# Routing chains on the vector engine, in two runs or in thirteen steps

## The chip, the cores and the metric

One core of a Trainium2 chip runs the whole program. The metric is the device time of one execution in microseconds. Five engines work side by side: TensorE (PE in the profile, its weight loads PEld), VectorE (DVE), ScalarE (ACT), GpSimd (POOL) and SyncE (SP), which issues most of the DMAs. They meet only at semaphores.

## The reference, cut to what matters

The input is 16 batches of 512 tokens with 512 features, in fp32. A layernorm, a cross-attention with 16 heads of 32 features and a gated residual come first. The second half is a mixture of experts with top-2 routing:

```python
x = x + tanh(g_xattn) * xattn(layernorm(x), ctx, ctx, ...)     # 16 heads, 512 x 512 scores
h = layernorm(x)
scores = softmax(h @ gate_w.T)                # 8 experts
top_scores, sel = top_k(scores, 2)            # ties go to the lower expert
# each token's row goes to its two experts, grouped by expert:
y = (silu(rows @ w1[e]) * (rows @ w3[e])) @ w2[e]
x = x + tanh(g_ffn) * sum over the two of (y * score)
```

## The kernel before, in words

The program has three stages, one after the other. `project_qkv` makes queries, keys and values. `attend_and_route` does the attention, the residual, the second layernorm and the routing. `run_experts` reads each expert's rows and multiplies. The change lies in the second stage alone.

That stage is one long sequence of slots. A slot is one head `h` (0 to 15) of a batch `b`, in four steps `kb` (0 to 3). We write a place as (h, kb) below. Every engine runs the same `slot(b, h)` sequence in its own order of instructions. Which work stands at which place is written out by hand: constants such as `PROJECT_AT` and `MASK_AT` name places, counted in steps from the batch's start (`divmod(59, KB)` is (14, 3)). Slot numbers b run from -1 to B+1, and the slots of number b also carry the later work on batch b-1.

In one step PE does two matmuls of the attention. L946 multiplies queries and keys into `smax_ps`, from which DVE takes the maximum over 512 columns (L795, into `m_cols`). `smax_ps` has two halves, so the matmul of step kb waits until the maximum of step kb-2 is out. L954 makes the scores again, with the maxima taken off, into `st_ps`, and ACT takes the exponential (L722). At step 3 PE adds eight matmuls of values (L989). At step 1 of every fourth head PE turns the maxima (L959).

Work on the batch before stands among these steps:

- At (0, 1), (4, 1), (8, 1) and (12, 1) DVE takes the reciprocal of the softmax sums of four heads (L802). SP stores it and loads it back spread over 128 partitions. At (1, 3), (5, 3), (9, 3) and (13, 3) POOL multiplies the heads' output by it (L681, `o_t`). ACT rounds it into `ot_hi`, and at (3, 0), (7, 0), (11, 0) and (15, 0) POOL makes the rest, `ot_lo` (L685).
- From (6, 3) on PE projects the output (L1007 to L1011). Its fourth part, at (7, 2), needs the `ot_lo` of (7, 0).
- At (1, ...) and (6, ...) POOL copies values into `v_ones` (L673).
- The gate's logits are ready at (14, 0). `route_scores` at (14, 1) takes off their maximum and ACT takes the exponential at (14, 2). At `MASK_AT`, (14, 3), DVE runs `route_mask`: nineteen small operations on 128x32 or 128x4 elements, nearly each waiting for the one before. They make the probabilities, the mask of the two best experts, and the weights and token numbers in the last columns of `xr`.
- At (0, 3) of the next slots PE counts ranks from the mask (L1042 to L1046) into `work_ps`. At (1, 1) DVE turns them into row numbers `slot_u` with eight operations (`route_slots`).
- POOL then sends the 128-row tiles of `xr` to their experts' rows with indirect DMAs (L697), eight a batch, one behind each of the slots h = 2 to 9 (`send_rows`).

POOL, like every engine, takes its instructions strictly in the order in which they are written.

## Time and profile before

| | us |
|---|---|
| median of three runs | 4614.2 |
| their range | 4613.18 to 4617.49 |
| profiled execution | 4608.01 |
| its span, first to last instruction | 4606.3 |
| PE busy in the span | 4392.1 |
| DVE, ACT, POOL busy | 2010.6, 1527.2, 696.3 |

The profiled execution is 6.2 us below the median of the runs, and 1.7 us of it lie outside the span. A row of a timeline gives the start, the length, the engine, the line, the operation with what it writes and reads, and in brackets the idle time ahead of it with what ended that. A number behind "x" counts the instructions that a row merges.

### The profile page before, as it was taken

The numbers are of one execution on the slowest core, as the hardware profiler recorded it, in microseconds if no ns is written. First come the engines' busy times: TensorE is split into PE (matmuls) and PEld (weight loads), VectorE is DVE, ScalarE is ACT, GpSimd is POOL, SyncE is SP. The second block draws the span as 40 slices with busy tenths as digits, with TensorE's granted clock in tenths as the row PEclk, the third lists the DMA queues.
The fourth block names the chain that finished last, engine by engine and source line by source line (L and its number), as shares of the span: only waits on it lengthen the run. The fifth ranks groups of instructions, "written<-read, shape, count | busy, mean of one in ns | idle before, by whom it ended". The sixth has DMA issues, their size and how long they took to land.

```text
span 4606.3 us, 73277 instructions
## 1 busy us (share of the span) xinstructions
PE 4392.1 (95%) x25418; PEld 3405.8 (74%) x25419; DVE 2010.6 (44%) x3935; ACT 1527.2 (33%) x2992; POOL 696.3 (15%) x542
## 2 busy tenths in 40 slices
PE   8999979999999999994999999999999999999999
PEld 7878834444444444442899999999999999999998
DVE  5555446666666666662323223233232232423322
ACT  2222224544444444441323223232232232323222
POOL 0000011222222222222102011102020020200100
PEclk9999979999999999996999999999999999999999
DMA  6666654544454455533212111213122131211111
GB/s 214 197 202 209 199 153 130 152 148 151 149 150 148 139 152 151 151 112 129 91 37 87 27 36 32 82 32 91 27 78 46 27 89 34 87 30 39 27 29 31
DMA packets 266601, 471.39 MB, mean 102 GB/s; under 512 B 47175, under 2 KB 67015, under 8 KB 266568
## 3 DMA queue, kind: packets, MB, share of 16 engines
q1 hardware_dynamic: 223528, 349.86, 25.9%
q0 software_dynamic: 43040, 121.13, 10.1%
q8 instruction: 16, 0.26, 0.0%
q14 instruction: 17, 0.14, 0.0%
HBM read 276.23 MB, written 176.82 MB: 98 GB/s over the span
## 4 chain that ended last, share of the span: by engine, by line
PE 52%; DMA 0%; DVE 0%; issue 0%; SPq 0%; ACT 0%; POOL 0%; ACTq 0%; POOLq 0%; DVEq 0%
PE up_ps L1365 11%; PE up_ps L1367 11%; PE up_ps L1366 11%; PE down_ps L1379 6%; PE down_ps L1381 6%; PE down_ps L1380 6%; PE turn_m_ps L1349 1%; DMA rows<-pad 0%; DMA xg<-rows 0%; DMA ident_m<-in_ident_dram 0%; POOL out_dram L1205 0%; DVE up_lo L1307 0%; ACT L1247 0%; ACT up_hi L1247 0%; SPq L1168 0%
## 5 line engine op out<-in xcount | busy, mean ns | idle before, releaser
L1365 PE MATMUL up_ps<-xt_hi,up_hi 128*128 128x256 f32 x4416 | 1237.4, 280 | 5.5 <-DVE up_lo L1307 5.5
L1367 PE MATMUL up_ps<-xt_lo,up_hi 128*128 128x256 f32 x4416 | 1233.0, 279 | 0.0
L1366 PE MATMUL up_ps<-xt_hi,up_lo 128*128 128x256 f32 x4416 | 1232.7, 279 | 0.0
L795 DVE TENSOR_REDUCE m_cols<-smax_ps 128x1 f32<-128x512 f32 x1024 | 671.9, 682 | 498.5 <-PE smax_ps L946 496.2
L1365 PEld LDWEIGHTS up_ps<-xt_hi,up_hi 128*128 128x128 f32 x4416 | 829.5, 188 | 9.1 <-issue 5.9
L1367 PEld LDWEIGHTS up_ps<-xt_lo,up_hi 128*128 128x128 f32 x4416 | 830.9, 188 | 0.0
L1366 PEld LDWEIGHTS up_ps<-xt_hi,up_lo 128*128 128x128 f32 x4416 | 826.7, 187 | 3.2
L722 ACT ACTIVATE p_exp<-st_ps 128x512 f32<-128x512 f32 x1024 | 593.0, 598 | 705.3 <-PE st_ps L954 694.4
L1326 DVE TENSOR_TENSOR h_raw<-gated_half,up_ps 128x256 f32<-128x256 f32 x552 | 232.2, 421 | 1119.3 <-ACT gated_half L1266 1119.2
L946 PE MATMUL smax_ps<-kst,qst 96*128 96x512 f32 x1024 | 477.8, 467 | 79.0 <-DVE m_cols L795 67.5
L1266 ACT ACTIVATE gated_half<-up_ps 128x256 f32<-128x256 f32 x552 | 211.5, 383 | 946.0 <-PE up_ps L1367 944.9
L1205 POOL DMA_INDIRECT out_dram<-y,id_u x138 | 214.4, 1554 | 2027.5 <-DVE y L1316 1988.8
L989 PE MATMUL pv_ps<-p_exp,v_ones 128*64 128x512 f32 x2048 | 516.6, 627 | 0.0
L946 PEld LDWEIGHTS smax_ps<-kst,qst 96*128 96x128 f32 x1024 | 197.5, 193 | 369.3 <-DVE m_cols L795 248.9
L1379 PE MATMUL down_ps<-down_hi,h_hi 128*128 128x512 f32 x1104 | 441.1, 400 | 0.0
L1381 PE MATMUL down_ps<-down_lo,h_hi 128*128 128x512 f32 x1104 | 435.2, 394 | 0.0
L1380 PE MATMUL down_ps<-down_hi,h_lo 128*128 128x512 f32 x1104 | 435.1, 394 | 0.0
L954 PE MATMUL st_ps<-qst,kst 97*128 97x512 f32 x1024 | 420.3, 411 | 5.5 <-ACT p_exp L722 4.5
L1266 ACT ACT_TABLE_LOAD x69 | 88.5, 1283 | 775.1 <-PE up_ps L1367 775.0
L1316 DVE TENSOR_SCALAR y<-down_ps,id_weight 128x512 f32<-128x512 f32 x140 | 104.3, 749 | 505.1 <-PE down_ps L1381 505.1
L989 PEld LDWEIGHTS pv_ps<-p_exp,v_ones 128*64 128x64 f32 x2048 | 128.3, 140 | 247.0 <-issue 237.1
L1321 DVE TENSOR_TENSOR h_lo<-h_raw,h_hi 128x256 fp32r<-128x256 f32 x552 | 281.0, 509 | 11.4 <-ACT h_hi L1261 0.4
(176 smaller groups left out, 5095.3 us busy)
## 6 DMA issues: line engine op xcount, KB each, us to landing
xg<-rows SPq DMA_DIRECT2D x70, 512.0 KB, 4.0
qst<-q_parts SPq DMA_DIRECT2D x128, 256.0 KB, 3.9
kst<-k_parts SPq DMA_DIRECT2D x128, 256.0 KB, 3.8
up_raw<-in_w_dram POOLq DMA_DIRECT2D x32, 1024.0 KB, 7.0
ctx_raw<-in_ctx_t_dram SPq DMA_DIRECT2D x16, 1024.0 KB, 6.8
x_tok<-in_x_dram SPq DMA_DIRECT2D x16, 1024.0 KB, 9.3
k_parts<-kst_hi SPq DMA_DIRECT2D x64, 256.0 KB, 6.2
k_parts<-kst_lo SPq DMA_DIRECT2D x64, 256.0 KB, 5.8
```

Of the source, the lines that this page charges most:

```text
L722: act.activation(p_exp[:, (h - 2) // 2 % 2, h % 2, kb, :], st_ps[:, kb % 2, :], ACT.Exp, scale=SCALE).then_inc(exp_done, 1)
L795: dve.tensor_reduce(m_cols[:, n % 2, KB * j + kb:KB * j + kb + 1], smax_ps[:, kb % 2, :], AX_X, ALU.max).then_inc(max_done, 1)
L946: pe.matmul(smax_ps[:, kb % 2, :], qst[0:SK, hf, blk], kst[0:SK, hf, :], start=True, stop=True).then_inc(smax_done, 1)
L954: pe.matmul(st_ps[:, kb % 2, :], kst[0:SK + 1, hw, blk], qst[0:SK + 1, hw, :], start=True, stop=True).then_inc(st_done, 1)
L989: last = pe.matmul(pv_ps[2 * HD * t:2 * HD * t + 2 * HD, :], v_ones[half][:, kb, hv + t, :], p_exp[:, par, t, kb, :], start=(kb == 0), sto ...
L1266: act.activation(gated_half[:, m % 2, :], up_ps[:, m % RING, 0, :], ACT.Silu).then_inc(silu_ready, 1)
L1365: pe.matmul(out, up_hi[:, w, k, cols], xt_hi[:, k, :], start=(k == 0), stop=False)
L1366: pe.matmul(out, up_lo[:, w, k, cols], xt_hi[:, k, :], start=False, stop=False)
L1367: last = pe.matmul(out, up_hi[:, w, k, cols], xt_lo[:, k, :], start=False, stop=(k == KT - 1))
L1379: pe.matmul(down_ps[:, t, :], h_hi[:, m, tok], down_hi[:, m, :], start=(m == 0), stop=False)
L1380: pe.matmul(down_ps[:, t, :], h_lo[:, m, tok], down_hi[:, m, :], start=False, stop=False)
L1381: last = pe.matmul(down_ps[:, t, :], h_hi[:, m, tok], down_lo[:, m, :], start=False, stop=(m == MB - 1))
```

## The change

Nothing that is computed changes. `route_mask` and `route_slots` become one function `route(b, i)` with thirteen steps of two or three operations. Step i stands behind the maximum of its own place: steps 0 to 8 at (14, 3), (15, 0) to (15, 3) and (0, 0) to (0, 3), steps 9 to 12 at (1, 3), (2, 0), (2, 1) and (2, 2). Ranks move from (0, 3) to (1, 1). POOL's eight sends move from one behind each slot h = 2 to 9 to two behind each slot h = 3 to 6. All engines run one more slot, h = 2, of number B+1.

```diff
@@ -485,6 +485,10 @@
                 return 0 <= H * b + h < H * B
             return True

+        def batch_in(b, late):
+
+            return not isinstance(b, int) or b - late <= B
+
         def past_first(b):

             return not isinstance(b, int) or b >= 2
@@ -513,9 +517,11 @@
         TURN_AT = [divmod(48 + k, KB) for k in range(KT)]
         X2T_AT = [divmod(48 + k, KB) for k in range(KT)]
         LOGITS_AT = divmod(53, KB)
-        TAKE_LOGITS_AT, TURN_LOGITS_AT, SCORES_AT, EXP_AT, MASK_AT = [divmod(55 + n, KB) for n in range(5)]
-
-        RANK_AT, SLOTS_AT = (0, 3), (1, 1)
+        TAKE_LOGITS_AT, TURN_LOGITS_AT, SCORES_AT, EXP_AT = [divmod(55 + n, KB) for n in range(4)]
+
+        MASK_STEPS, SLOT_STEPS = 9, 4
+        ROUTE_AT = [59 + i for i in range(MASK_STEPS)] + [59 + MASK_STEPS + 3 + i for i in range(SLOT_STEPS)]
+        RANK_AT = divmod(59 + MASK_STEPS + 1 - KB * H, KB)

         block = ctx.enter_context(nc.Block())

@@ -535,7 +541,7 @@
                 slot(B - 1, h)
             for h in range(H):
                 slot(B, h)
-            for h in range(2):
+            for h in range(3):
                 slot(B + 1, h)

         @block.sync
@@ -686,8 +692,9 @@
                     if (h, kb) == MOMENTS_AT and not first:
                         pool.wait_ge(var_eps2_ready, b)
                         pool.tensor_tensor(small[:, 7, :], small[:, 6, :], neg_half[:], ALU.pow).then_inc(rstd2_ready, 1)
-                if 2 <= h < 2 + 2 * TT and past_first(b):
-                    send_rows(b - 2, h - 2)
+                if 3 <= h < 3 + TT and past_first(b):
+                    send_rows(b - 2, 2 * (h - 3))
+                    send_rows(b - 2, 2 * (h - 3) + 1)

             def send_rows(c, n):

@@ -814,10 +821,10 @@
                             dve.tensor_copy(logits_t[:], work_ps).then_inc(logits_t_ready, 1)
                         if (h, kb) == SCORES_AT:
                             route_scores(b)
-                        if (h, kb) == MASK_AT:
-                            route_mask(b)
-                    if (h, kb) == SLOTS_AT and past_first(b):
-                        route_slots(b - 1)
+                    for i, at in enumerate(ROUTE_AT):
+                        late, at = divmod(at, KB * H)
+                        if (h, kb) == divmod(at, KB) and (past_first(b) if late else not first) and batch_in(b, late):
+                            route(b - late, i)
             def residual(b, t):

                 n = TT * (b - 1) + t + 1
@@ -855,71 +862,85 @@
-            def route_mask(b):
...
-            def route_slots(b):
...
+            def routed(b, n):
+
+                dve.wait_ge(route_step, RT_STEPS * (b - 1) + n)
...
+            def route(b, i):
+
+                prob = rt[:, 2]
+                if i == 0:
+                    dve.wait_ge(exp_gate_ready, b)
+                    dve.tensor_reduce(r4[:, 1], rt[:, 1], AX_X, ALU.add).then_inc(route_step, 1)
+                    routed(b, 2)
+                    dve.reciprocal(r4[:, 2], r4[:, 1]).then_inc(route_step, 1)
+                elif i == 1:
+                    routed(b, 3)
+                    dve.tensor_tensor(prob, rt[:, 1], wide(r4[:, 2]), ALU.mult).then_inc(route_step, 1)
+                    routed(b, 4)
+                    dve.tensor_reduce(r4[:, 3], prob, AX_X, ALU.max).then_inc(route_step, 1)
...
+                elif i == 4:
+                    routed(b, 9)
+                    dve.scalar_tensor_tensor(rt[:, 6], rt[:, 5], -2.0, prob, ALU.mult, ALU.add).then_inc(route_step, 1)
+                    routed(b, 10)
+                    dve.tensor_reduce(r4[:, 5], rt[:, 6], AX_X, ALU.max).then_inc(route_step, 1)
+                elif i == 5:
+                    routed(b, 11)
+                    dve.tensor_tensor(rt[:, 7], rt[:, 6], wide(r4[:, 5]), ALU.is_equal).then_inc(route_step, 1)
+                    routed(b, 12)
+                    dve.tensor_tensor(rt[:, 8], rt[:, 7], rev, ALU.mult).then_inc(route_step, 1)
...
+                elif i == 7:
+                    routed(b, 15)
+                    dve.tensor_tensor(rt[:, 10], rt[:, 5], rt[:, 9], ALU.add).then_inc(route_step, 1)
+                    routed(b, 16)
+                    dve.tensor_copy(mask[:], rt[:, 10]).then_inc(mask_ready, 1)
+                elif i == 8:
+                    pairs = xr[:, :, D:D + 2 * E].rearrange("p t (e c) -> p t e c", c=2)
+                    dve.scalar_tensor_tensor(pairs[:, :, :, 1], prob, gate[:, 1:2], rt[:, 10], ALU.mult, ALU.mult).then_inc(route_step, 1)
+                    dve.tensor_copy(pairs[:, :, :, 0], wide(tok_id[:])).then_inc(route_step, 1)
+                    routed(b, 18)
+                    dve.tensor_scalar(tok_id[:], tok_id[:], float(S), None, ALU.add).then_inc(route_step, 1)
+                elif i == 9:
+                    dve.wait_ge(ranked, b)
+                    ranks = work_ps[:, 0:TT * E].rearrange("p (t e) -> p t e", e=E)
+                    spread = carry[:].unsqueeze(1).to_broadcast([P, TT, E])
+                    dve.tensor_tensor(rt[:, 11], ranks, spread, ALU.add).then_inc(route_step, 1)
+                    routed(b, 20)
+                    dve.tensor_tensor(carry[:], carry[:], work_ps[:, TT * E:TT * E + E], ALU.add).then_inc(route_step, 1)
+                elif i == 10:
+                    dve.tensor_tensor(rt[:, 3], rt[:, 11], rt[:, 5], ALU.mult).then_inc(route_step, 1)
+                    dve.tensor_tensor(rt[:, 4], rt[:, 11], rt[:, 9], ALU.mult).then_inc(route_step, 1)
+                elif i == 11:
+                    routed(b, 23)
+                    dve.tensor_reduce(r4[:, 7], rt[:, 3], AX_X, ALU.add).then_inc(route_step, 1)
+                    dve.tensor_reduce(r4[:, 8], rt[:, 4], AX_X, ALU.add).then_inc(route_step, 1)
+                else:
+                    routed(b, 25)
+                    dve.tensor_copy(slot_u[:, 0], r4[:, 7]).then_inc(route_step, 1)
+                    routed(b, RT_STEPS)
+                    dve.tensor_copy(slot_u[:, 1], r4[:, 8]).then_inc(slots_ready, 1)
```

## Rows read from the trace of the kernel before

**Rows 1.** The profile page, section 1: busy time, share of the span, instructions.

```profile
PE 4392.1 (95%) x25418; PEld 3405.8 (74%) x25419; DVE 2010.6 (44%) x3935; ACT 1527.2 (33%) x2992; POOL 696.3 (15%) x542
```

**Rows 2.** PE's waits, 700 to 2080 us: total, times, longest.

```profile
PE smax_ps L946 <- DVE m_cols L795: 65.8, 29, 4.9
PE work_ps L1009 <- POOL ot_lo L685: 7.8, 12, 1.0
```

**Rows 3.** Timeline of PE: (15, 0) to (0, 1); (3, 0) to (4, 1).

```profile
1160.96 0.50 PE L946 MATMUL smax_ps<-kst,qst 96*128 96x512 f32 x1
...
1166.19 0.80 PE L946 MATMUL smax_ps<-kst,qst 96*128 96x512 f32 x1 [4.02 <-DVE m_cols L795]
...
1173.23 0.27 PE L959 MATMUL turn_ps<-cst,m_cols 128*16 128x128 f32 x1
...
1186.06 0.50 PE L946 MATMUL smax_ps<-kst,qst 96*128 96x512 f32 x1
...
1188.89 1.94 PE L989 MATMUL pv_ps<-p_exp,v_ones 128*64 128x512 f32 x8
...
1191.80 0.28 PE L959 MATMUL turn_ps<-cst,m_cols 128*16 128x128 f32 x1
```

**Rows 4.** Timeline of DVE from (14, 3) to (2, 3).

```profile
1159.80 0.17 DVE L883 TENSOR_REDUCE r<-rt 128x4 f32<-128x32 f32 x1
...
1161.42 1.09 DVE L891 TENSOR_TENSOR rt<-rt,r 128x32 f32<-128x32 f32 x1
...
1165.33 0.17 DVE L905 TENSOR_SCALAR tok_id<-tok_id 128x4 f32<-128x4 f32 x1
...
1173.95 0.93 DVE L802 RECIPROCAL recip<-sums 16x128 f32<-16x128 f32 x1
...
1182.18 2.57 DVE L795 TENSOR_REDUCE m_cols<-smax_ps 128x1 f32<-128x512 f32 x4 [0.97 <-PE smax_ps L946]
```

**Rows 5.** Windows: us, busy PE, PEld, DVE, ACT, POOL, granted clock, DMA, GB/s.

```profile
1166.00:1172.70 6.70, 6.50 (x14) 2.72 (x15) 2.12 (x4) 1.19 (x2) 0.00 (x0) 0.50 0.81 264
...
722.00:725.50 3.50, 3.27 (x8) 1.06 (x9) 0.69 (x1) 1.38 (x3) 0.18 (x1) 0.52 0.22 53
```

**Rows 6.** Timeline of PE: turns of the maxima at (12, 1) and (0, 1).

```profile
774.57 0.27 PE L959 MATMUL turn_ps<-cst,m_cols 128*16 128x128 f32 x1
...
801.82 0.27 PE L959 MATMUL turn_ps<-cst,m_cols 128*16 128x128 f32 x1
...
1146.39 0.28 PE L959 MATMUL turn_ps<-cst,m_cols 128*16 128x128 f32 x1
...
1984.86 0.27 PE L959 MATMUL turn_ps<-cst,m_cols 128*16 128x128 f32 x1
...
2010.36 0.27 PE L959 MATMUL turn_ps<-cst,m_cols 128*16 128x128 f32 x1
```

**Rows 7.** Groups of DVE: line, shapes, count, busy us, mean ns, idle.

```profile
L916 DVE TENSOR_TENSOR rt<-rt 128x32 f32<-128x32 f32 x16 | 2.9, 183 | 0.0
```

**Rows 8.** Timeline of POOL at (15, 0) and in slots 2 to 7.

```profile
1161.18 1.29 POOL L685 TENSOR_TENSOR ot_lo<-o_t,ot_hi 128x512 fp32r<-128x512 f32 x1 [0.74 <-ACT ot_hi L741]
...
1182.44 1.28 POOL L681 TENSOR_TENSOR o_t<-o_pack,recip_rows 128x512 f32<-128x512 f32 x1 [19.00 <-DMA o_pack<-staged]
...
1188.23 0.96 POOL L697 DMA_INDIRECT rows<-xr,slot_u  x1 [0.30 <-issue]
...
1206.12 0.99 POOL L697 DMA_INDIRECT rows<-xr,slot_u  x1 [0.17 <-issue]
1207.14 1.30 POOL L685 TENSOR_TENSOR ot_lo<-o_t,ot_hi 128x512 fp32r<-128x512 f32 x1
```

**Rows 9.** Timeline of PE: three waits.

```profile
721.37 0.50 PE L954 MATMUL st_ps<-qst,kst 97*128 97x512 f32 x1 [1.54 <-ACT p_exp L722]
...
1302.31 0.51 PE L1009 MATMUL work_ps<-wo_hi,ot_hi 128*128 128x512 f32 x1 [1.01 <-POOL ot_lo L685]
...
2123.00 0.80 PE L1009 MATMUL work_ps<-wo_hi,ot_hi 128*128 128x512 f32 x1 [13.49 <-POOL ot_lo L685]
```

More of the change, by code:

```diff
@@ L856, in wide @@
                 return ap.unsqueeze(2).to_broadcast([P, TT, E])
-            def step_of(b):
-                n = [0]
-                def step(ins):
-                    n[0] += 1
-                    ins.then_inc(route_step, 1)
-                def done():
-                    dve.wait_ge(route_step, RT_STEPS * (b - 1) + n[0])
-                return step, done, n
+            def routed(b, n):
+                dve.wait_ge(route_step, RT_STEPS * (b - 1) + n)
             def route_scores(b):
-                step, done, n = step_of(b)
@@ L871, in route_scores @@
                 dve.wait_ge(logits_turned, b)
                 logits = work_ps[:, 0:TT * E].rearrange("p (t e) -> p t e", e=E)
[L873 to L874 removed]
+                dve.tensor_reduce(r4[:, 0], logits, AX_X, ALU.max).then_inc(route_step, 1)
+                routed(b, 1)
                 dve.tensor_tensor(rt[:, 0], logits, wide(r4[:, 0]), ALU.subtract).then_inc(shifted_ready, 1)
[L876 to L906 removed]
@@ L908, in route_slots @@
-            def route_slots(b):
-                step, done, n = step_of(b)
-                n[0] = 19
-                dve.wait_ge(ranked, b)
-                ranks = work_ps[:, 0:TT * E].rearrange("p (t e) -> p t e", e=E)
-                spread = carry[:].unsqueeze(1).to_broadcast([P, TT, E])
-                step(dve.tensor_tensor(rt[:, 11], ranks, spread, ALU.add)); done()
-                step(dve.tensor_tensor(carry[:], carry[:], work_ps[:, TT * E:TT * E + E], ALU.add))
-                step(dve.tensor_tensor(rt[:, 3], rt[:, 11], rt[:, 5], ALU.mult))
-                step(dve.tensor_tensor(rt[:, 4], rt[:, 11], rt[:, 9], ALU.mult)); done()
-                step(dve.tensor_reduce(r4[:, 7], rt[:, 3], AX_X, ALU.add))
-                step(dve.tensor_reduce(r4[:, 8], rt[:, 4], AX_X, ALU.add)); done()
-                step(dve.tensor_copy(slot_u[:, 0], r4[:, 7])); done()
-                dve.tensor_copy(slot_u[:, 1], r4[:, 8]).then_inc(slots_ready, 1)
-                assert n[0] == RT_STEPS, n
+            def route(b, i):
+                prob = rt[:, 2]
+                if i == 0:
[8 more added lines that the diff above has]
+                    dve.tensor_reduce(r4[:, 3], prob, AX_X, ALU.max).then_inc(route_step, 1)
+                elif i == 2:
+                    routed(b, 5)
+                    dve.tensor_tensor(rt[:, 3], prob, wide(r4[:, 3]), ALU.is_equal).then_inc(route_step, 1)
+                    routed(b, 6)
+                    dve.tensor_tensor(rt[:, 4], rt[:, 3], rev, ALU.mult).then_inc(route_step, 1)
+                elif i == 3:
+                    routed(b, 7)
+                    dve.tensor_reduce(r4[:, 4], rt[:, 4], AX_X, ALU.max).then_inc(route_step, 1)
+                    routed(b, 8)
+                    dve.tensor_tensor(rt[:, 5], rt[:, 4], wide(r4[:, 4]), ALU.is_equal).then_inc(route_step, 1)
+                elif i == 4:
[8 more added lines that the diff above has]
+                    dve.tensor_tensor(rt[:, 8], rt[:, 7], rev, ALU.mult).then_inc(route_step, 1)
+                elif i == 6:
+                    routed(b, 13)
+                    dve.tensor_reduce(r4[:, 6], rt[:, 8], AX_X, ALU.max).then_inc(route_step, 1)
+                    routed(b, 14)
+                    dve.tensor_tensor(rt[:, 9], rt[:, 8], wide(r4[:, 6]), ALU.is_equal).then_inc(route_step, 1)
+                elif i == 7:
[28 more added lines that the diff above has]
+                    dve.tensor_copy(slot_u[:, 1], r4[:, 8]).then_inc(slots_ready, 1)
```

28 lines of the change are left out of this document (removed).

## The prediction

> **What bounds the kernel now.** Start with the page's busy times: PE works 95% of the span, DVE 44% [rows 1]. So only PE's path counts, and a cost on DVE or POOL is real where PE waits for it. PE's waits in the attention stage come next [rows 2]. Two lines matter. L946 waits 65.8 us for maxima, up to 4.9 us at a time. L1009 waits 7.8 us for POOL's `ot_lo`, never over 1.0 us.
>
> The timeline of PE shows where the first wait lies [rows 3]. It stands at (15, 2) and is 4.02 us long. DVE ran the routing chain then, from 1159.80 to 1165.5 us [rows 4]: 5.7 us for nineteen operations, behind which the maxima of (15, 0) and (15, 1) had to queue. Two things follow the wait. The granted clock is 0.50 for the next 6.7 us, so TensorE runs at 1.2 instead of 2.4 GHz [rows 5]. And only then the normal pace returns.
>
> **What the chain costs.** In this batch PE takes 1173.23 - 1160.96 = 12.27 us from (15, 0) to the turn at (0, 1). The same work in a plain stretch, (3, 0) to (4, 1), takes 1191.80 - 1186.06 = 5.74 us [rows 3]. The excess is 6.53 us, of which 4.0 are the wait and most of the rest is the low clock. To get the mean we take the stretch from the turn at (12, 1) to the one at (0, 1). It is 26.84 us in this batch [rows 3, 6], and 25.97 us in the mean of the fourteen slots 1 to 14, the first 27.25, the last 25.50 [rows 6]. So the mean excess is 6.53 - 0.87 = 5.66 us. Slot 15 has no further heads' maxima and slot 16 is the tail, so fourteen slots pay: **79.2 us**, the whole that the first run of steps can give back.
>
> **What the thirteen steps cost, part one: (14, 3) to (0, 3).** A step is two operations of about 0.22 us each, so 0.44 us on DVE. Whether PE feels it depends on kb. In a plain head PE issues its four steps in 1188.89 - 1186.06 = 2.8 us and the eight value matmuls in 1.9 us [rows 3]. The maximum of kb = 1 is needed at once, for kb = 3. The maxima of kb = 2 and 3 are needed only in the next head, 1.9 us later. So steps behind kb = 1, 2 and 3 are covered by the value matmuls, three of them 1.3 us in a head. Steps behind kb = 0 are not. That is (15, 0), where POOL's `ot_lo` and `v_ones` hold the multiply a little more (it takes about 0.5 us of PE), and (0, 0), 0.44 us. At (0, 1) the reciprocal of 0.93 us stands in the same head [rows 4]. With 0.9 us of steps behind it and 0.5 at (0, 3) the last maximum is about 0.2 us late. The ranks take about 0.4 us of PE at either place, and at (1, 1) some 0.3 of it fall into a wait that PE has anyway. Together 0.5 + 0.44 + 0.1 - 0.3 = about 0.7 us a slot, from 0.4 to 1.1: **9.8 us** for fourteen.
>
> **Part two: step 10 at (2, 0).** It is two multiplies of SBUF by SBUF, 183 ns in the mean each [rows 7], overlapping, and behind kb = 0. Alone it would cost PE 0.25 us. But POOL's `o_t` starts at 1182.44, 8.49 us behind the reciprocal at 1173.95 [rows 4, 8]. The maximum of (2, 0) starts 8.2 us behind it [rows 4] and lasts 0.65 us, in the changed kernel perhaps 0.3 us earlier. So the multiply comes just as POOL has begun, and POOL works 1.28 us. What then happens can be read in the chain of before: L891, the same kind of multiply, took 1.09 us instead of 0.19 and ended at 1162.51, and POOL's L685 ended at 1162.47 [rows 4, 8]. The old slot operations ran at (1, 1), where POOL was idle. I take 1.2 us a slot, between 0.25 (no collision) and 1.45 (the whole of `o_t` ahead).
>
> That rests on one operation here. The Trainium skill ("SBUF — State Buffer", section on SBUF's two separate sides) has a rule for it: DVE and GpSimd share a port pair under an exclusive lock, and an instruction of DVE with two SBUF inputs waits until a GpSimd instruction that reads SBUF is through. By the rule step 10 costs the 1.2 us and the net comes out as below. Without it step 10 would cost 0.25 us and leave the clock alone, 23 us less in all. The trace agrees with the rule at L891 (1.09 us); at (2, 0) no row of before shows it.
>
> Will the clock fall there? A wait of 1.54 us was followed by 3.5 us at 0.52, a wait of 1.01 us by a matmul of 0.51 us, which is full speed [rows 5, 9]. A wait of 1.2 us or a little more lies between. A low stretch of 3.5 us costs up to 1.7 us. I take 0.7 us, from 0 to 1.7. Part two: 1.9 us a slot, **26.6 us**, from 3.5 to 44.
>
> **Part three: two sends a slot.** This is the edit that looks free. POOL's order between `o_t` of (5, 3) and `ot_lo` of (7, 0) was: one send, `v_ones`, one send. It becomes: two sends, `v_ones`, two sends. A send right behind another takes 0.30 + 0.96 = 1.26 us of the queue [rows 8], so `ot_lo` is 2 x 1.26 = 2.52 us later. There is no slack for it: `ot_lo` started at 1207.14 right behind the send of 1206.12 + 0.99, so POOL's queue sets it, and PE's L1009 already waits for it in 12 slots, 7.8 us in all [rows 2]. PE waits 2.52 us longer, in fourteen slots (2 to 15, the ones with sends): 35.3 us. If `ot_lo` had slack this would be zero, but that the wait exists excludes it. Queued behind the waiting L1009 are the maxima's matmuls of (7, 3) and all that follows, so nothing of it is hidden. The wait is then about 0.6 + 2.5 = 3.1 us. Both a wait of 1.54 us and one of 4.02 us were followed by the low clock [rows 5, 9]. After 4.02 us the low stretch was 6.7 us, after 1.54 us 3.5 us, and part of it may pass within the wait. I take 1.3 us, from 0 to 2.5. Part three: 3.82 us a slot, **53.5 us**, from 35 to 70.
>
> **The rest.** In the tail `ot_lo` is again queued behind the sends, and PE waits 13.49 us for it [rows 9]. Here four sends instead of two lie ahead of it: **2.5 us**. The other moved steps have cover. Steps 11 and 12 stand behind kb = 1 and 2 of head 2, 0.8 us of DVE under 1.9 us of value matmuls. The mask is ready at (0, 2), long ahead of the ranks at (1, 1), and the row numbers at (2, 2) ahead of the first send. The sends themselves end at slot 6, long before DVE overwrites `xr` at (11, 1). SP's queue and its DMAs are not moved past anything. The additional slot of number B+1 is empty but for steps that stood one slot earlier; their operations are the same. All these: 0, within 2 us.
>
> **The sum.** 9.8 + 26.6 + 53.5 + 2.5 = 92.4 us are added and 79.2 us go, so +13.2 us. Against the profiled execution of 4608.0 us that is 4621.2 us. The median of the runs shown lies 6.2 us above it, so the forecast for it is **4627 us**.
>
> **The rivals.**
>
> 1. *Faster, by a light step 10 and a clock that stays up.* If `o_t` and step 10 miss each other, and a wait of 3.1 us at L1009 leaves the clock at full, then 9.8 + 3.5 + 35.3 + 2.5 = 51.1 us stand against 79.2: 28 us faster, 4586 us. For it speaks that PE's matmuls around (7, 2) are denser than at the chain; against it the low clock after 1.54 us [rows 5, 9].
> 2. *A wash.* Step 10 costs 0.7 us and no clock, part three as forecast: 9.8 + 9.8 + 53.5 + 2.5 = 75.6 against 79.2, so -3.6 us, 4611 us. It decides at step 10: below a wait of about 1.1 us the clock stays.
> 3. *Clearly slower.* Both waits bring the low clock in every slot, step 10 at 1.45 + 1.7 us and part three at 2.52 + 2.5 us: 9.8 + 44 + 70 + 2.5 = 126 against 79, +47 us, 4661 us. It needs every slot to pay like the one of 6.53 us at the chain; the mean there was 0.87 us less.
> 4. *The split does not do what it says*, because a step waits for the one ahead of it beyond its place. The old operations followed each other at 0.22 us, so this has little for it; it would leave PE's wait at (15, 2).
>
> **How the numbers follow.** The forecast has a chance of 0.50, with 4616 to 4645 us as its own range; rival 1 has 0.23, rival 2 0.15, rival 3 0.09, rival 4 0.03. A difference under 0.2%, 9 us, can't be told from none. Rival 1 with the part of rival 2 beyond 9 us makes 0.26 faster. Most of rival 2 and the lower edge of the forecast make 0.22 same. The rest, 0.52, is slower. The range reaches from rival 1 to most of the way to rival 3: 4586 to 4654 us.
>
> **What would show it.** Right: L946's wait for maxima falls from 65.8 us to under 30 and none is at (15, 2). L1009's wait for `ot_lo` rises from 7.8 to about 44 us, some 3 us at a time, with a granted clock near 0.5 behind it. One of the two multiplies of step 10 takes over 1 us. On POOL two sends stand between `v_ones` and `ot_lo` of (7, 0). The prediction is wrong if L1009 does not wait longer, or if the clock behind it stays at 1.00, or if the stretch from the turn at (12, 1) to that at (0, 1) does not fall to about 21 us.

## The result, and the profile after

The changed kernel is slower by 0.6%: 4641.7 us as median of five runs (4636.3 to 4643.2), against 4614.2 us for the kernel before (five runs, 4607.2 to 4617.5). The ratio is 1.006, with an interval from 1.0045 to 1.0074. The forecast was 4627 us, with a range from 4586 to 4654 us.

The profiled execution took 4643.05 us, 35.0 us more than the profiled one of before. The medians differ by 27.5 us. The working below is of profiled executions, as in the prediction.

The profile page of the changed kernel, section 1, answers to [rows 1]:

```profile
PE 4400.5 (95%) x25418; PEld 3407.0 (73%) x25419; DVE 1982.8 (43%) x3935; ACT 1523.4 (33%) x2992; POOL 695.1 (15%) x542
```

The numbers of instructions are the same. DVE works 28 us less. Nothing here tells why PE ends later.

PE's waits of the changed kernel, 700 to 2110 us (total, times, longest), answer to [rows 2]. The lines have new numbers: the matmul of the maxima is L967, that of the fourth part of the projection at (7, 2) is L1030.

```profile
PE work_ps L1030 <- POOL ot_lo L691: 66.2, 14, 5.4
PE smax_ps L967 <- DVE m_cols L802: 22.2, 43, 1.1
PE st_ps L975 <- ACT p_exp L729: 6.8, 15, 2.3
```

The wait for maxima fell from 65.8 to 22.2 us, and its longest from 4.9 to 1.1 us: the stall at (15, 2) is gone. The wait for `ot_lo` rose from 7.8 us (8.7 in this longer window) to 66.2 us, in all fourteen slots that have sends. One long wait has left, and another of the same size has come.

PE's timeline of the changed kernel, the turns at (12, 1), (0, 1), (4, 1) and (8, 1), the wait at (7, 2), and the one in the tail:

```profile
1253.21 0.27 PE L980 MATMUL turn_ps<-cst,m_cols 128*16 128x128 f32 x1
...
1273.99 0.27 PE L980 MATMUL turn_ps<-cst,m_cols 128*16 128x128 f32 x1
...
1293.30 0.28 PE L980 MATMUL turn_ps<-cst,m_cols 128*16 128x128 f32 x1
...
1314.78 0.80 PE L1030 MATMUL work_ps<-wo_hi,ot_hi 128*128 128x512 f32 x1 [4.90 <-POOL ot_lo L691]
...
1317.22 3.68 PE L1010 MATMUL pv_ps<-p_exp,v_ones 128*64 128x512 f32 x8
...
1323.50 0.27 PE L980 MATMUL turn_ps<-cst,m_cols 128*16 128x128 f32 x1
...
2159.54 0.80 PE L1030 MATMUL work_ps<-wo_hi,ot_hi 128*128 128x512 f32 x1 [16.97 <-POOL ot_lo L691]
```

From (12, 1) to (0, 1) PE now needs 20.78 us, not 26.84 as in [rows 3, 6]. Behind the wait of 4.90 us the eight value matmuls take 3.68 us, not 1.94 as in [rows 3]. The granted clock says why. Windows of the changed kernel, with the columns of [rows 5]:

```profile
1314.70:1321.00 6.30, 6.22 (x14) 2.44 (x15) 2.04 (x3) 0.60 (x1) 0.03 (x1) 0.52 0.25 76
1321.00:1328.00 7.00, 7.00 (x31) 4.31 (x31) 4.82 (x7) 2.54 (x5) 0.00 (x0) 1.00 0.13 47
```

For 6.3 us TensorE ran at 0.52 of its clock, which is 1.2 instead of 2.4 GHz.

POOL's timeline of the changed kernel from (5, 3) to (7, 0) shows the queue ahead of `ot_lo`:

```profile
1306.25 1.28 POOL L687 TENSOR_TENSOR o_t<-o_pack,recip_rows 128x512 f32<-128x512 f32 x1 [11.40 <-DMA recip_rows<-recip_dram]
1307.69 0.99 POOL L704 DMA_INDIRECT rows<-xr,slot_u  x1 [0.16 <-issue]
1308.99 0.97 POOL L704 DMA_INDIRECT rows<-xr,slot_u  x1 [0.31 <-issue]
1309.96 1.05 POOL L679 COPY v_ones<-v_in 128x1024 f32<-128x1024 f32 x1
1311.18 0.99 POOL L704 DMA_INDIRECT rows<-xr,slot_u  x1 [0.17 <-issue]
1312.47 0.96 POOL L704 DMA_INDIRECT rows<-xr,slot_u  x1 [0.30 <-issue]
1313.46 1.27 POOL L691 TENSOR_TENSOR ot_lo<-o_t,ot_hi 128x512 fp32r<-128x512 f32 x1
```

Two sends, `v_ones`, two sends, and `ot_lo` at once behind them: this is the order that was foretold. But something else is there that was not foretold: `o_t` itself comes late. It starts 12.16 us behind its reciprocal in the mean of slots 2 to 14, against 10.38 before. (The 11.40 us in the first row are POOL's idle time, not this delay. Some rows of `o_t`, such as that of [rows 8], name `o_pack` instead. In the changed kernel the parts of it that an `o_t` needs landed at least 11.8 us ahead, and `recip_rows` 0.15 to 0.24 us ahead, so it is `recip_rows` that counts.)

**Where the time went.** The four turns of a slot cut it into stretches. These are their means over slots 2 to 14, in us (the last stretch over slots 1 to 14). The last column is PE's wait at (7, 2), which is part of the second stretch. It is counted from the start of one matmul to the start of the next, less the usual 0.24 us, and so comes out 0.15 us longer than the idle time in the views of waits.

| kernel | (0,1) to (4,1) | (4,1) to (8,1) | (8,1) to (12,1) | (12,1) to (0,1) | wait at (7,2) |
|---|---|---|---|---|---|
| before | 18.65 | 23.08 | 25.37 | 25.97 | 0.76 |
| after | 19.3 | 30.02 | 25.38 | 20.85 | 5.04 |

For fourteen slots that makes -5.12 x 14 = -71.7 us in the last stretch. The first adds 0.65 x 13 = 8.4 us, and with 1.5 us in slot 15 about 10. The second adds 6.93 x 13 + 4.4 (slot 15) = 94.5 us. The wait in the tail grew from 13.49 [rows 9] to 16.97 us, 3.5 more. The sum is +36 us, and the profiled executions show +35.0.

A plain second stretch, without sends, takes 22.12 us in slot 1 of the changed kernel and 22.16 in that of before; we take 22.13. So the excess of a slot was 0.95 us before and is 7.89 us now: 5.04 of waiting and 2.85 of everything else, nearly all of it the low clock (an estimate from the window above: 6.3 us at 0.52 lose 3.0 us).

### The profile page after: what moved, and what is told of

It reads as the page before. It is cut to its first block, busy times and chain, and to the rows that moved or that the text cites. A ratio compares the mean times of both kernels' runs of the same rounds, so it can differ in the third digit from the quotient of the medians.

```text
span 4641.4 us, 73277 instructions
## 1 busy us (share of the span) xinstructions
PE 4400.5 (95%) x25418; PEld 3407.0 (73%) x25419; DVE 1982.8 (43%) x3935; ACT 1523.4 (33%) x2992; POOL 695.1 (15%) x542
## 4 chain that ended last, share of the span: by engine, by line
PE 52%; DMA 0%; DVE 0%; issue 0%; SPq 0%; ACT 0%; POOL 0%; ACTq 0%; POOLq 0%; DVEq 0%
PE up_ps L1386 11%; PE up_ps L1388 11%; PE up_ps L1387 11%; PE down_ps L1402 6%; PE down_ps L1400 6%; PE down_ps L1401 6%; PE turn_m_ps L1370 1%; DMA rows<-pad 0%; DMA xg<-rows 0%; DMA ident_m<-in_ident_dram 0%; POOL out_dram L1226 0%; DVE up_lo L1328 0%; ACT L1268 0%; ACT up_hi L1268 0%; SPq L1189 0%
## 5 line engine op out<-in xcount | busy, mean ns | idle before, releaser
L967 PE MATMUL smax_ps<-kst,qst 96*128 96x512 f32 x1024 | 472.8, 464 | 37.6 <-DVE m_cols L802 25.7
L967 PEld LDWEIGHTS smax_ps<-kst,qst 96*128 96x128 f32 x1024 | 196.9, 192 | 331.2 <-DVE m_cols L802 215.4
```

The costliest lines, as they stand in the source:

```text
L967: pe.matmul(smax_ps[:, kb % 2, :], qst[0:SK, hf, blk], kst[0:SK, hf, :], start=True, stop=True).then_inc(smax_done, 1)
```

## The experiments

All ratios are against the kernel before, measured beside it on the same chip, with 95% intervals. The prediction has the stall at (15, 2) worth about 79 us, and lets the two more sends a slot take 53.5 us of it back at (7, 2), through their own time in POOL's queue and the low clock behind. Each expectation names a theory and a rival that puts a part of the loss elsewhere.

**The thirteen steps with the old sends.** POOL sends one tile behind each of h = 2 to 9 again, everything else is as in the changed kernel.

```diff
-                if 3 <= h < 3 + TT and past_first(b):
-                    send_rows(b - 2, 2 * (h - 3))
-                    send_rows(b - 2, 2 * (h - 3) + 1)
+                if 2 <= h < 2 + 2 * TT and past_first(b) and not (isinstance(b, int) and b > B):
+                    send_rows(b - 2, h - 2)
```

> The thirteen steps of the changed kernel, with POOL's sends back at one behind each slot h = 2 to 9. Theory: the loss of the changed kernel comes from the sends alone, in two parts: two more sends in POOL's queue between o_t of (5, 3) and ot_lo of (7, 0) (2.5 us), and four sends in a row whose transfers hold up the store of the reciprocals at (4, 1), so that o_t itself starts about 1.7 us later; the low clock behind the wait makes each worse. Then the stretch from the turn at (4, 1) to that at (8, 1) goes back from 30.0 to about 23.1 us, the others stay as in the changed kernel (20.9 and 19.3 us), and the time is 4614 - 14 x 4.4 = about 4552 us, from 4545 to 4565. Rival: it is the split itself, with PE no longer waiting at (15, 2) and the key and query loads falling elsewhere, that makes the reciprocals' round trip at (4, 1) late. Then o_t still starts 12 us behind the reciprocal, PE still waits over 2 us at (7, 2), and the time is about 4585 to 4600 us.

Measured: 4573.1 us, ratio 0.990 (0.988 to 0.992). So the split by itself is a gain of 42 us, and the sends cost 69 us. The time lies between the theory's range and the rival's, and `o_t` of (5, 3) starts 11.57 us behind its reciprocal, near the rival's 12. PE's waits of this kernel, 700 to 2070 us:

```profile
PE work_ps L1029 <- POOL ot_lo L691: 23.3, 12, 2.7
```

With the same sends the kernel before had 7.8 us here. Something other than the number of sends makes `ot_lo` late.

**The old chain with the new sends.** The counterpart: the kernel before, with nothing but POOL's part of the change, two sends behind each of h = 3 to 6.

> The kernel before, its chains in two runs at (14, 3) and (1, 1), with only the sends changed: two behind each slot h = 3 to 6. Theory (sends alone make the loss): the stretch from the turn at (4, 1) to that at (8, 1) goes from 23.1 to about 30 us, the wait at (15, 2) with its low clock stays, and the time is 4614 + 14 x 6.9 = about 4711 us, from 4695 to 4720. Rival (only the two sends in POOL's queue count, the late o_t comes from the split): the stretch is about 28 us, the time 4675 to 4690 us.

Measured: 4691.8 us, ratio 1.0165 (1.015 to 1.018), just above the rival's range and below the theory's. PE's waits of this kernel, 700 to 2070 us:

```profile
PE smax_ps L947 <- DVE m_cols L796: 62.9, 27, 4.7
PE work_ps L1010 <- POOL ot_lo L685: 56.1, 13, 5.1
```

Both stalls stand side by side here: the maxima's is as before, and that at (7, 2) is there without any step of the split. The sends alone cost 77 us. `o_t` of (5, 3) starts 11.58 us behind its reciprocal: the sends without the steps make it 1.20 us late, the steps without the sends 1.19, both together 1.78.

**No send between `o_t` of (5, 3) and `ot_lo` of (7, 0).** The changed kernel, with a table of places. Four sends stay at h = 3 and 4, four go to h = 7 and 8.

```diff
+        SEND_AT = (3, 3, 4, 4, 7, 7, 8, 8)
...
+                for n in range(2 * TT):
+                    if SEND_AT[n] == h and past_first(b):
+                        send_rows(b - 2, n)
```

> The thirteen steps, and the sends two behind each of the slots h = 3, 4, 7 and 8: four in a row before (4, 1) as in the changed kernel, but none between o_t of (5, 3) and ot_lo of (7, 0). Theory: o_t still starts 12 us behind the reciprocal of (4, 1), as the four sends stand where they stood, but ot_lo now follows it with only v_ones between, so PE's wait at (7, 2) is under 1 us. Time about 4545 to 4558 us, the stretch (4, 1) to (8, 1) 22.2 to 23 us. Rival (what holds ot_lo is not POOL's queue): the wait stays over 3 us and the time over 4600 us.

Measured: 4547.4 us, ratio 0.9855 (0.984 to 0.987). The wait at (7, 2) is 0.3 us in the mean. The low clock goes with it: the excess of the second stretch is 0.47 us in all. So the place of four sends decides 94 us.

**All sends late.** The same, with (7, 7, 8, 8, 9, 9, 10, 10).

> The thirteen steps, and the sends two behind each of the slots h = 7 to 10: none ahead of the reciprocals at (4, 1) and none between o_t of (5, 3) and ot_lo of (7, 0). Theory (the transfers of the sends hold up the store of the reciprocals): o_t starts under 10 us behind the reciprocal at (4, 1) instead of 12, there is no wait at (7, 2), and the stretch (4, 1) to (8, 1) is 22.1 us as in slot 1, which has no sends. Time about 4540 to 4550 us, unless DVE then waits at (11, 1) for the last sends to land before it overwrites their rows, which would show as a longer stretch (8, 1) to (12, 1). Rival (the split itself makes o_t late): o_t starts 12 us behind the reciprocal here too.

Measured: 4535.8 us, ratio 0.983 (0.982 to 0.985). In this kernel no send stands ahead of (4, 1) either. PE's waits, 700 to 2110 us:

```profile
PE work_ps L1031 <- POOL ot_lo L692: 12.4, 2, 11.6
```

Of the 12.4 us, 11.6 are the wait in the tail. And `o_t` of (5, 3) starts 10.10 us behind its reciprocal, where it was 10.38 before, 12.16 in the changed kernel and 12.25 in the run before this one, which differs only in where four of its sends stand: ahead of the store. This is the missing part: the sends of h = 3 and 4 act on `o_t` of (5, 3) as well, through the memory queues.

**The reciprocals stored first.** SP stores the reciprocals of a group (`recip_dram`) and loads them back spread. It does so at the end of its slot, behind the loads of keys and queries. SP's timeline shows one such place, (0, 1). Of before:

```profile
1169.91 1.12 SPq L554 DMA_DIRECT2D kst<-k_parts  x2
...
1175.72 0.51 SPq L603 DMA_DIRECT2D recip_dram<-recip  x1
1177.27 0.64 SPq L606 DMA_DIRECT2D recip_rows<-recip_dram  x1
```

Of the changed kernel, in the same view:

```profile
1274.40 1.22 SPq L560 DMA_DIRECT2D kst<-k_parts  x2
...
1276.56 0.50 SPq L609 DMA_DIRECT2D recip_dram<-recip  x1
1281.08 0.64 SPq L612 DMA_DIRECT2D recip_rows<-recip_dram  x1
```

Before, PE's stall at (15, 2) put 5.8 us between the start of the key loads and the store, and the store was through in 1.55 us. Now PE comes earlier, the store follows the loads after 2.2 us, and takes 4.52 us. To test this, `spread_recip` was moved ahead of the loads, once in the changed kernel, once in that with late sends:

```diff
+                if h % GH == 0 and group_exists(b, h // GH - 2):
+                    spread_recip()
                 if not first and not tail and h in (0, 2):
...
                 if h % GH == 0 and group_exists(b, h // GH):
                     place_m_rows()
-                if h % GH == 0 and group_exists(b, h // GH - 2):
-                    spread_recip()
```

> The changed kernel with one edit in SP's queue: at every fourth slot the store and load of the reciprocals are issued ahead of the slot's key and query loads instead of behind them. Theory: o_t is late in the changed kernel because the small store of the reciprocals stands behind 1 MB of loads (and behind the sends' transfers at (4, 1)); its landing took 4.1 us in the median instead of 1.6. Then the store lands in about 1.6 us, o_t of (1, 3) starts about 8 us behind its reciprocal instead of 11.3 and o_t of (5, 3) about 9 us behind its own instead of 12.0. PE's wait at (7, 2) goes from 4.7 to about 2 us, and the time from 4642 to about 4600 us (14 x 3 us with the clock). At (2, 0) o_t may now meet the two multiplies of step 10, which would cost up to 1 us a slot there. Rival (the landing is late for another reason, the sends' transfers alone): the stretch (4, 1) to (8, 1) stays at 30 us and the time within 1% of 4642.

> Thirteen steps, the sends two behind each slot h = 7 to 10, and the reciprocals ahead of the key and query loads. Theory: without sends ahead of it o_t of (5, 3) is early enough already (22.2 us from (4, 1) to (8, 1), no wait), so the earlier store gives nothing there: 4530 to 4545 us, as with the late sends alone (4536). It can be slower where the earlier o_t of (1, 3) meets step 10 at (2, 0), up to 14 x 1 us. Rival (the loads of keys and queries were on a path): faster than 4525 us.

Both missed, and by far: 4858.2 us, ratio 1.053 (1.051 to 1.055), and 4846.9 us, ratio 1.051 (1.049 to 1.053). The edit had put a wait of its own in. PE's waits of the first, 700 to 2110 us:

```profile
PE st_ps L975 <- DMA qst<-m_rows: 186.5, 41, 6.5
```

SP waits for the reciprocal and for its store; and `place_m_rows`, which puts the maxima into `qst`, now stood behind that wait and behind the loads. PE's scores need it at once. These two runs say nothing of the total. But `o_t` of (5, 3) came 9.17 us behind its reciprocal in the first, not 12.16, so the queue order does act there.

**Maxima first, then reciprocals, then loads.** The order that the two misses teach, in the changed kernel:

```diff
+                if h % GH == 0 and group_exists(b, h // GH):
+                    place_m_rows()
+                if h % GH == 0 and group_exists(b, h // GH - 2):
+                    spread_recip()
                 if not first and not tail and h in (0, 2):
...
-                if h % GH == 0 and group_exists(b, h // GH):
-                    place_m_rows()
-                if h % GH == 0 and group_exists(b, h // GH - 2):
-                    spread_recip()
```

> The changed kernel, its sends as they are, and in SP's queue at every fourth slot first the row of maxima, then the reciprocals' store and load, then the key and query loads. (The earlier run with the reciprocals first left the row of maxima behind the loads, and PE waited for that row.) Theory: the store lands in 1.4 us instead of 4.1, o_t of (5, 3) starts about 9 us behind its reciprocal instead of 12.0, PE's wait at (7, 2) falls from 4.7 to about 2 us a slot and the stretch (4, 1) to (8, 1) from 30.0 to about 24.5 to 26 us; no new wait for the row of maxima. Time 4642 - 14 x 4.5 = about 4580 us. Rival (the late o_t does not matter, the two sends in POOL's queue are the whole loss): the stretch stays over 28 us, the time over 4615 us.

Measured: 4593.9 us, ratio 0.996 (0.994 to 0.997). The new sends are all in, and still this is 48 us better than the changed kernel. `o_t` of (5, 3) starts 10.39 us behind the reciprocal, 1.77 us earlier, and the wait at (7, 2) is 1.77 us shorter. The expectation had 3 us. The store did gain 2.8 us, but the load back, which now has the large loads behind it, takes 1.1 us longer to reach `o_t`. PE's waits, 700 to 2070 us:

```profile
PE work_ps L1030 <- POOL ot_lo L691: 42.9, 14, 3.9
```

**Two sends fewer in between, four still ahead of the store at (4, 1).** The changed kernel with the table (3, 3, 4, 4, 5, 6, 7, 7).

> The thirteen steps and the sends two behind h = 3 and 4, one behind h = 5 and 6, two behind h = 7. Against the changed kernel only the two additional sends between o_t of (5, 3) and ot_lo of (7, 0) are gone. Theory: ot_lo comes 2.5 us earlier, o_t stays 12 us behind its reciprocal, PE's wait is about 2.3 us instead of 4.7 and is followed by the low clock in about half of the slots: the stretch (4, 1) to (8, 1) is 25 to 26 us, the time about 4575 to 4590 us, close to the run with one send a slot (4573), which has three sends ahead of (4, 1) instead of four. Rival (the fourth send ahead of (4, 1) makes the late o_t): clearly slower than 4590 us.

Measured: 4581.9 us, ratio 0.993 (0.991 to 0.994). The wait is 2.56 us, 2.48 less than in the changed kernel, for two sends. PE's waits, 700 to 2070 us:

```profile
PE work_ps L1031 <- POOL ot_lo L692: 31.1, 13, 3.0
```

Seven kernels now stand in one table, all means over slots 2 to 14. "Computed" is 0.76 us + 1.26 us for each send over two between `o_t` and `ot_lo` + the lateness of `o_t` over 10.38 us, with 0.76 and 10.38 from the first row and 1.26 from [rows 8]. The sends ahead are those of the slot that POOL issues before SP issues the store at (4, 1).

| kernel | sends ahead | store to load at (4,1) | load to `o_t` | `o_t` (5,3) behind reciprocal | sends between | computed | wait at (7,2) | rest of the excess |
|---|---|---|---|---|---|---|---|---|
| before | 3 | 3.30 | 5.36 | 10.38 | 2 | | 0.76 | 0.19 |
| steps, old sends | 3 | 4.11 | 5.74 | 11.57 | 2 | 1.95 | 1.94 | 0.83 |
| chain, new sends | 4 | 4.25 | 5.60 | 11.58 | 4 | 4.48 | 4.46 | 1.92 |
| after | 4 | 4.81 | 5.61 | 12.16 | 4 | 5.06 | 5.04 | 2.85 |
| 4, 1, 1, 2 | 4 | 4.92 | 5.56 | 12.21 | 2 | 2.59 | 2.56 | 1.47 |
| no send between | 4 | 4.84 | 5.68 | 12.25 | 0 | 0.11 | 0.29 | 0.18 |
| maxima, reciprocals first | 4 | 2.01 | 6.72 | 10.39 | 4 | 3.29 | 3.27 | 1.82 |

The computed wait is within 0.03 us of the measured one in all rows but that without sends between. There it is 0.18 us too low, as in some of its slots nothing is left to wait for. So two causes add up at (7, 2): the sends in POOL's queue, and the reciprocals' way through the memory queues.

The last column does not follow the wait alone. In the changed kernel even the shortest of the thirteen waits, 3.13 us in slot 5, is followed by 6.8 us at the low clock. Its row, and a window with the columns of [rows 5]:

```profile
1123.29 0.79 PE L1030 MATMUL work_ps<-wo_hi,ot_hi 128*128 128x512 f32 x1 [3.13 <-POOL ot_lo L691]
...
1122.80:1129.60 6.80, 6.31 (x14) 2.53 (x15) 2.04 (x3) 0.60 (x1) 0.43 (x1) 0.50 0.34 96
```

In the kernel with the old chain and the new sends a wait of 4.40 us is followed by only 3.4 us of it, and so it is in ten of its thirteen slots. The same views:

```profile
1240.53 0.50 PE L1010 MATMUL work_ps<-wo_hi,ot_hi 128*128 128x512 f32 x1 [4.40 <-POOL ot_lo L685]
...
1241.20:1244.60 3.40, 3.40 (x10) 1.25 (x10) 2.04 (x3) 0.60 (x1) 0.00 (x0) 0.50 0.01 4
1244.60:1250.00 5.40, 5.40 (x25) 3.71 (x21) 2.71 (x4) 1.71 (x4) 0.00 (x0) 1.00 0.51 143
```

The Trainium skill ("DMA: Bandwidth & Descriptors", section "Queues, rings and completion order") says that each DMA engine takes the descriptors of one queue in their order and goes round between the queues that have work. By this a store behind loads on SP's queue waits for them, and it shares the engines with POOL's sends. The traces agree: the store takes 2.01 us ahead of the loads and 4.81 us behind them, with the sends the same.

**The slot operations where `o_t` is.** For the disputed step 10 we go to the kernel before, where `o_t` of (1, 3) starts 8.5 us behind the reciprocal, and move `route_slots` from (1, 1) to (2, 0). One more slot is run, as in the change, and POOL's sends are kept out of it.

```diff
-        RANK_AT, SLOTS_AT = (0, 3), (1, 1)
+        RANK_AT, SLOTS_AT = (0, 3), (2, 0)
```

> The kernel before with only route_slots moved, from (1, 1) to (2, 0), so that its eight operations meet POOL's o_t, which starts 8.5 us behind the reciprocal. Nothing else is changed. Theory of the port: a multiply of two SBUF operands waits until POOL's instruction is through, so one of L914 to L917 or the mean of L916 and L917 rises from 0.18 to near 1 us, and the stretch (0, 1) to (4, 1) goes from 18.65 us to about 20.8: 1.25 us for the operations, which stand behind kb = 0 now, and 0.9 for the port, more if the clock falls. Time 4614 + 14 x 2.2 = about 4645 us. Rival (no blocking at this place): the operations keep their 0.18 us, the stretch is 19.9 us, the time about 4630 us.

Measured: 4659.7 us, ratio 1.010 (1.008 to 1.012). The first stretch is 22.4 us, not 18.65. Groups of DVE in this kernel, with the columns of [rows 7]:

```profile
L916 DVE TENSOR_TENSOR rt<-rt 128x32 f32<-128x32 f32 x16 | 11.7, 730 | 0.0
L917 DVE TENSOR_TENSOR rt<-rt 128x32 f32<-128x32 f32 x16 | 2.9, 180 | 0.0
```

The first of the two multiplies takes 730 ns in the mean, against 183 in [rows 7]. The second, issued behind it when POOL is through, takes 180. One place of it, in DVE's and POOL's timeline of this kernel:

```profile
1199.69 1.29 POOL L681 TENSOR_TENSOR o_t<-o_pack,recip_rows 128x512 f32<-128x512 f32 x1 [18.80 <-DMA o_pack<-staged]
...
1200.28 0.75 DVE L916 TENSOR_TENSOR rt<-rt 128x32 f32<-128x32 f32 x1
```

The multiply ends at 1201.03, right behind `o_t` at 1200.98. The mechanism of part two is real, and holds the multiply 0.55 us. The slot loses 3.8 us here, more than the 2.2 expected, since the eight operations come on top of it and PE's wait brings the low clock, in each of the thirteen slots. PE's row at the same place, and a window behind it with the columns of [rows 5]:

```profile
1202.52 0.68 PE L946 MATMUL smax_ps<-kst,qst 96*128 96x512 f32 x1 [1.66 <-DVE m_cols L795]
...
1203.00:1206.00 3.00, 3.00 (x8) 0.77 (x8) 0.76 (x2) 1.11 (x2) 1.89 (x2) 0.50 0.24 94
```

**No step behind kb = 0.** Of part one the prediction said that only steps behind kb = 0 are felt. This kernel has the late sends, and its steps stand at kb = 1, 2 and 3 alone. One more slot, h = 3, of number B+1 is run for the last step.

```diff
-        ROUTE_AT = [59 + i for i in range(MASK_STEPS)] + [59 + MASK_STEPS + 3 + i for i in range(SLOT_STEPS)]
-        RANK_AT = divmod(59 + MASK_STEPS + 1 - KB * H, KB)
+        ROUTE_AT = [59, 61, 62, 63, 65, 66, 67, 69, 70] + [73, 74, 75, 77]
+        RANK_AT = divmod(71 - KB * H, KB)
```

> Thirteen steps and late sends, and no step behind a maximum of kb = 0: steps 0 to 8 at (14, 3), (15, 1) to (15, 3), (0, 1) to (0, 3), (1, 1), (1, 2), ranks at (1, 3), steps 9 to 12 at (2, 1), (2, 2), (2, 3) and (3, 1). Theory: only the steps behind kb = 0 cost PE time, some 0.5 us at (15, 0) and 0.4 us each at (0, 0) and (2, 0), as the maximum of kb = 1 is wanted at once while those of kb = 2 and 3 have the value matmuls as cover. Then the stretch (12, 1) to (0, 1) goes from 21.1 to about 20.4 us and (0, 1) to (4, 1) from 19.3 to about 18.7, and the time from 4536 to about 4520 us. Rival (the steps cost nothing at all, what is left above a plain slot comes from elsewhere): 4536 us, within 0.2%.

Measured: 4542.8 us, ratio 0.985 (0.984 to 0.987): not faster than with late sends alone, where 16 us were expected. The medians are 7 us apart, and the intervals of the two ratios overlap. The last stretch did fall to 20.32 us, from 21.1. But the first rose from 19.3 to 20.7. PE's and ACT's waits of this kernel, 700 to 2110 us, tell what took it back:

```profile
PE st_ps L975 <- ACT p_exp L729: 17.8, 33, 1.7
```

```profile
ACT ot_hi L748 <- POOL o_t L687: 67.0, 35, 11.8
```

PE waits 17.8 us for exponentials. ACT's queue holds `ot_hi` of (2, 3) ahead of them, and that waits for `o_t` of (1, 3), which starts 12.1 us behind its reciprocal. (The 67.0 us are of all four places. In the first stretch ACT waits 2.54 us a slot for `o_t` here and 1.69 in the changed kernel, and PE then 0.96 and 0.25 us for exponentials.) It is the late store again, at (0, 1).

**Everything together.** The kernel with late sends and no step behind kb = 0, and SP's order of maxima, reciprocals, loads.

> All that the runs point to: thirteen steps, none behind kb = 0, the sends two behind each slot h = 7 to 10, and SP's order row of maxima, reciprocals, loads. Theory: in the run without steps behind kb = 0 the stretch (12, 1) to (0, 1) had come down to the plain 20.3 us, but (0, 1) to (4, 1) was 20.7 us, with ACT in its queue behind ot_hi of (2, 3), which waits for the late o_t of (1, 3). With o_t 9 us behind its reciprocal ACT is free again and that stretch is 18.6 us. Time 4543 - 14 x 2 = about 4514 us, from 4505 to 4525. Rival (the late exponentials come from the slot steps behind (2, 1) to (2, 3), not from o_t): the stretch stays over 20 us and the time at 4540 us.

Measured: 4510.4 us (4508.3 to 4510.6, five runs), ratio 0.978 (0.976 to 0.979): 2.2% faster than the kernel before. Its waits, 700 to 2070 us:

```profile
PE work_ps L1030 <- POOL ot_lo L691: 11.5, 1, 11.5
PE smax_ps L967 <- DVE m_cols L802: 9.9, 15, 0.7
...
PE st_ps L975 <- ACT p_exp L729: 2.8, 6, 0.5
```

All of the first line is the tail. The maxima are down to 9.9 us, the exponentials to 2.8 us. The stretches are 18.68, 22.22, 25.37 and 20.32 us. The first, which was 20.7 us with SP's old order, is at the length of before. The granted clock from 700 to 2020 us is 1.00, where it was 0.97 before and 0.96 in the changed kernel. Page of this kernel, section 1:

```profile
PE 4358.6 (97%) x25418; PEld 3395.8 (75%) x25419; DVE 1979.1 (44%) x3935; ACT 1526.5 (34%) x2992; POOL 694.0 (15%) x542
```

## Why the prediction came out as it did

The sign held, and so did the main mechanism at its place: the stall at (15, 2) goes, and the sends bring a wait with a low clock at (7, 2). One of the two further costs, at (2, 0), did not come, and a second cause of the wait at (7, 2) was not seen. The sum of +13.2 us on the profiled execution was 22 us short of the 35.0 measured. Step by step:

- **The gain, -79.2 us.** Right. The last stretch without any felt step is 20.32 us (the run with no step behind kb = 0), and it was 25.97: 5.65 us a slot, 79.1 in fourteen.
- **Part one, 9.8 us.** Close. The steps behind kb = 0 cost 20.85 - 20.32 = 0.53 us a slot in the last stretch, 7.4 us. Between the two runs with late sends, which differ in the places of the steps alone, it is 21.05 - 20.32 = 0.73 us, 10.2 us. What the prediction named first, `ot_lo` blocking the multiply at (15, 0), is there: step 1 takes 678 ns in the mean. Groups of DVE in the changed kernel, 700 to 2110 us, step 1 and the two of step 10:

```profile
L886 DVE TENSOR_TENSOR rt<-rt,r 128x32 f32<-128x32 f32 x14 | 9.5, 678 | 0.0
L934 DVE TENSOR_TENSOR rt<-rt 128x32 f32<-128x32 f32 x14 | 2.6, 184 | 0.0
L933 DVE TENSOR_TENSOR rt<-rt 128x32 f32<-128x32 f32 x14 | 2.5, 181 | 0.0
```

- **Part two, 26.6 us.** This step failed. L933 and L934 are step 10, and they take 181 and 184 ns: no collision. The step that failed is the one that put `o_t` of (1, 3) 8.49 us behind the reciprocal. In the changed kernel it starts 11.13 us behind it (mean of slots 2 to 14; one is 1275.10 and 1286.43), when step 10, at 1283.6 us, is long through. The prediction read the 8.49 us off the kernel before as if it were fixed. But it held a store that PE's stall had kept clear of the loads. Take the stall away and the store is late. The whole first stretch rose by 0.65 us, not 1.9; the order of SP alone takes 0.45 of it back (18.85 us), so most of that too is the late `o_t`, by way of ACT and not of the port: with that order ACT's wait for `o_t` there falls from 1.69 to 0.17 us a slot, and PE's for exponentials goes below 0.1 us.
- **Part three, 53.5 us.** Right in place and kind, too small in size: 94.5 us. The sends' own share, 2.52 us a slot, was right: two sends less bring 2.48 us. Two terms were mis-sized. The wait grew by 4.28 us and not 2.52, since `o_t` of (5, 3) starts 1.78 us later. "SP's queue and its DMAs are not moved past anything" was true of the written order and false of the time. Four sends now end close ahead of the store of the reciprocals, and without the stall the stage runs closer together. Each of the two alone makes `o_t` 1.2 us late. And the low clock costs 2.7 us more a slot than before, not 1.3. The prediction took a wait of 3.1 us; runs with a mean wait of 3.3 and of 4.5 us lose 1.8 and 1.9 us to it, and only the changed kernel 2.85. There the low stretch lasts 6.8 us in all of slots 2 to 14, and nothing here shows why.
- **The tail, 2.5 us.** It is 3.5 us.

Rival 1 was right that `o_t` and step 10 miss each other, but it needed a clock that stays up behind the wait at (7, 2), and it fell there to 0.52. Rival 2 was right that step 10 costs little, and fell because part three was 41 us dearer than it took. Rival 3 had part three at 70 us, still too low, and a collision at (2, 0) that did not happen. Rival 4 fell at once: no wait is left at (15, 2).

That the total lay near the forecast owes something to chance: part two was 17 us too dear, part three 41 us too cheap.

**Open.** With the old sends `o_t` of (5, 3) starts 1.19 us later in the kernel with steps than in the kernel before, at the same number of sends. The table splits it: the store takes 0.81 us of it longer, the load back 0.38. Why is not settled. What the rows show is that the last send ahead of the store starts 6.1 us before it in the kernel before, 4.4 us with the steps and old sends, and 2.1 us in the changed kernel. Whether that distance does it was not tested.

## What to carry to other kernels

Where a stall is removed, every duration read behind it is in doubt, above all the time of a small transfer: the stall may have kept it clear of large ones. Count instructions that are bunched in one queue twice, once for the queue that they stand in, and once for the memory queues that they fill. A small store on which an engine waits belongs ahead of the bulk loads of its queue, but never ahead of a transfer that is needed sooner than it.

## What the runs showed of the hardware

- The store of the reciprocals took 1.5 to 2.0 us ahead of the loads (means of the four places, with maxima and reciprocals first). At (0, 1) it took 1.55 us when it followed the key loads after 5.8 us, and 4.52 us when it followed them after 2.2 us. At (4, 1) four indirect DMAs ahead of it make the difference between 2.84 and 4.84 us, in kernels with the same order on SP (late sends, and no send between). From the load back to `o_t` it took 5.4 to 5.7 us there, and 6.7 us when the load was issued ahead of the large loads.
- The low clock does not come at one length of a wait. At (7, 2), with the old sends, an idle time of 1.79 us brought it and one of 2.66 us did not. None under 1.79 us did at that place, though the one of 1.54 us in [rows 9] did. With the table 4, 1, 1, 2 ten slots with 2.26 to 3.02 us of idle time had it, and two with 2.18 and 2.44 us did not. The rest of the excess was about 0.2 us without it, mostly 1.8 us with it, and up to 3.3 us where it stayed for 6.8 instead of 3.4 us.
- The port that POOL and DVE share: a 128x32 multiply with both inputs in SBUF took 730 ns in the mean where it met `o_t` and 183 where it did not, and ended with it. The Trainium skill ("SBUF — State Buffer", section "SBUF: two separate sides") calls this an exclusive lock, and the run with the slot operations at (2, 0) agrees.
